# A column broadcast over the rows: four transposes of the repeated column in place of ones by a diagonal tile

**Trace summary.** One profiled execution on the slowest core, in us unless ns is written; L12 is line 12 of the kernel. 1 busy time (PEld: TensorE's weight loads), 2 busy tenths in 40 slices (PEclk: granted clock), 3 DMA queues, 4 the chain that ended last, 5 costly groups with the idle time before them and its releaser, 6 DMA issues.

```text
span 1298.9 us, 23190 instructions
## 1 busy us (share of the span) xinstructions
PE 1193.1 (92%) x8470; PEld 913.9 (70%) x8470; DVE 982.2 (76%) x1940; ACT 830.5 (64%) x1409; POOL 747.9 (58%) x953
## 2 busy tenths in 40 slices
PE   6688999999999999999999999999999999996854
PEld 5568778777777777777776867777777777774531
DVE  3457788887878788787878878787878878785744
ACT  2254777676676777676577767667676766756534
POOL 5147565684756566574656658475556757563311
PEclk9989999999999999999999999999999999997868
DMA  4101001020201011010101102020100102000000
GB/s 111 49 1 50 1 34 34 1 66 1 66 1 50 17 34 33 1 66 2 49 18 34 33 2 66 1 66 1 50 17 13 54 2 66 2 1 17 1 17 17
DMA packets 30768, 37.05 MB, mean 29 GB/s; under 512 B 4672, under 2 KB 22208, under 8 KB 30656
## 3 DMA queue, kind: packets, MB, share of 16 engines
q1 hardware_dynamic: 30656, 35.56, 8.7%
HBM read 27.17 MB, written 8.39 MB: 27 GB/s over the span
## 4 chain that ended last, share of the span: by engine, by line
PE 70%; POOL 18%; DVE 5%; issue 4%; ACT 1%; DMA 1%; POOLq 0%; SPq 0%; DVEq 0%; ACTq 0%
PE PS L800 47%; PE PS L954 9%; PE PS L941 9%; POOL x L347 6%; POOL rstd L342 4%; PE PS L817 3%; POOL sL L357 3%; POOL mask L374 2%; POOL veps L339 1%; POOL nmean L340 1%; DVE attn L744 1%; PE PS L962 1%; DVE stats L602 1%; PE PS L928 1%; DVE x L750 1%
## 5 line engine op out<-in xcount | busy, mean ns | idle before, releaser
L744 DVE TENSOR_TENSOR attn<-PS,adjF 128x1024 f32<-128x1024 f32 x256 | 302.3, 1218 | 38.2 <-PE PS L941 37.8
L538 ACT ACTIVATE attn<-attn 128x1024 f32<-128x1024 f32 x256 | 263.6, 1055 | 96.4 <-DVE attn L744 94.9
L369 POOL TENSOR_TENSOR mask<-adjH,adjL 128x512 f32<-128x512 f32 x64 | 82.2, 1298 | 189.6 <-PE PS L800 189.5
L339 POOL TENSOR_SCALAR veps<-mv 128x2 f32<-128x2 f32 x128 | 32.5, 254 | 234.4 <-DVE mv L606 226.2
L347 POOL TENSOR_SCALAR x<-x,nmean,rstd 128x256 f32<-128x256 f32 x256 | 142.4, 564 | 23.8 <-POOL rstd L342 23.8
L954 PE MATMUL PS<-attn,A 128*32 128x512 f32 x1024 | 135.8, 613 | 3.8 <-ACT attn L538 3.5
L598 DVE TENSOR_TENSOR xTL<-PS,xTH 128x512 fp32r<-128x512 f32 x96 | 65.7, 685 | 91.4 <-ACT xTH L454 63.2
L374 POOL TENSOR_SCALAR mask<-mask 128x512 f32<-128x512 f32 x64 | 124.5, 1946 | 5.6
L800 PE MATMUL PS<-adjH,sH 128*128 128x512 f32 x256 | 106.4, 416 | 9.5 <-DVE adjL L598 8.1
L386 POOL TENSOR_TENSOR adjF<-adjH,adjL 128x512 f32<-128x512 f32 x64 | 82.8, 1294 | 54.4 <-DVE attn L744 54.4
L800 PE MATMUL PS<-adjL,sH 128*128 128x512 f32 x256 | 101.4, 396 | 0.0
(11 more groups left out here) (149 smaller groups left out, 3748.3 us busy)
## 6 DMA issues: line engine op xcount, KB each, us to landing
adjN<-in_adj SPq DMA_DIRECT2D x16, 1024.0 KB, 5.5
x<-in_x SPq DMA_DIRECT2D x16, 512.0 KB, 3.9
out<-x SPq DMA_DIRECT2D x16, 512.0 KB, 2.9
raw<-in_L_gnn_W SPq DMA_DIRECT2D x4, 256.0 KB, 6.9
raw<-in_L_gnn_W SPq DMA_DIRECT2D x1, 512.0 KB, 4.8
raw<-in_L_gnn_Wp SPq DMA_DIRECT2D x2, 128.0 KB, 5.1
bias<-in_L_gnn_b SPq DMA_DIRECT2D x1, 128.0 KB, 4.4
raw<-in_L_gnn_C SPq DMA_DIRECT2D x8, 4.0 KB, 1.6
```

What stands on the lines that cost most here:

```text
L369: pool.tensor_tensor(mask[:, m, :], f32(adjH[p][:, m, :]), f32(adjL[p][:, m, :]), ALU.add)\
L538: act.activation(a[:], a[:], ACT.Tanh).then_inc(act_S.sem, 1)
L744: dve.tensor_tensor(attn[(2 * i + j) % 4][:], PS[:, first:first + 2, :], adjF[:, m:m + 1, :].broadcast_to([P, 2, N]), ALU.mult).then_inc(d ...
```

**Starting point.**

- median of 3 runs: 1292.81 us (1292.68 to 1299.21)
- the profiled execution: 1301.05 us, span 1298.9 us
- mean granted clock of TensorE: 0.971
- PE busy: 1193.1 us, 92%
- DVE busy: 982.2 us, 76%
- ACT busy: 830.5 us, 64%
- POOL busy: 747.9 us, 58%
- chain that ended last: PE 70%, POOL 18%, DVE 5%, issue 4%

**Reference program.**

```python
x = _layernorm(x + _L0_gnn_ref(x, adj, ...))     # three graph convolutions
x = _layernorm(x + _L1_gnn_ref(x, adj, W, a))    # attention
x = _layernorm(x + _L2_gnn_ref(x, adj, W))       # mean over neighbours, two weights
x = _layernorm(x + _L3_gnn_ref(x, adj, Wp, bp, C))  # 8 heads, tanh

def _L1_gnn_ref(hidden_state, adjacent_matrix, W, a):
    Wh = jnp.einsum('bsi,io->bso', hidden_state, W)
    Wh1 = Wh @ a[:OUT_F, :]
    Wh2 = Wh @ a[OUT_F:, :]
    e = Wh1 + jnp.swapaxes(Wh2, 1, 2)
    e = jax.nn.leaky_relu(e, negative_slope=ALPHA)
    attention = jnp.where(adjacent_matrix > 0.5, e, NEG_INF)
    attention = jax.nn.softmax(attention, axis=1)
    h_prime = jnp.einsum('bst,bto->bso', attention, Wh)
    return jax.nn.elu(h_prime)
```

**Patch.** The diagonal tile, its unit `dg` and the tile of ones are gone. Unit `bc` waits for `w1col` itself and does four transposes, one for each column: the column is read as a 128x128 tile by repeating it along the free dimension, so its transpose has the column along the free dimension in all 128 rows. The bank, the place in TensorE's list and all other units stay.

```diff
@@ VectorE's list
-        2.ag0 3.dg 2.n3.0 4.aT0 4.aT1 4.aT2 4.aT3 2.u1 3.m0 3.m1 2.ag1 3.m2 2.n3.1 4.g0.0 3.m3 4.g0.1 3.rs 2.vT0
+        2.ag0 2.n3.0 4.aT0 4.aT1 4.aT2 4.aT3 2.u1 3.m0 3.m1 2.ag1 3.m2 2.n3.1 4.g0.0 3.m3 4.g0.1 3.rs 2.vT0
@@ tiles
-        diag = el[:, 1, :].rearrange("p (t n) -> p t n", t=T)
-        ident, ones = sb("ident", [P, P]), sb("ones", [P, P])
+        ident = sb("ident", [P, P])
@@ GpSimd, once at the start
-            pool.memset(ones[:], 1.0).then_inc(zeroed, 1)
-            pool.wait_ge(zeroed, 4)
+            pool.wait_ge(zeroed, 3)
@@ VectorE
-                elif name == "dg":
-
-                    dve.wait_ge(dve_d.sem, dve_d.at(b, 1))
-                    dve.wait_ge(zeroed, 5)
-                    dve.tensor_tensor(diag, ident[:].rearrange("p (o n) -> p o n", o=1).broadcast_to([P, T, P]),
-                                      w1col[:].rearrange("p (t o) -> p t o", o=1).broadcast_to([P, T, P]), ALU.mult)\
-                        .then_inc(dve_dg.sem, 1)
@@ TensorE
                 elif name == "bc":
 
-                    pe.wait_ge(dve_dg.sem, dve_dg.at(b, 0))
+                    pe.wait_ge(dve_d.sem, dve_d.at(b, 1))
                     free(name, b)
-                    pe.matmul(bank(name), ones[:], diag.rearrange("p t n -> p (t n)"), start=True, stop=True).then_inc(pe_bc.sem, 1)
+                    for t in tt:
+                        last = pe.transpose(bank(name)[:, t * P:(t + 1) * P], w1col[:, t:t + 1].broadcast_to([P, P]), ident[:])
+                    last.then_inc(pe_bc.sem, 1)
```

More of the change, by code:

```diff
@@ L244, in build @@
         dve_mv = {i: signal(f"dve_mv{i}", 2) for i in "1234"}
-        dve_d, dve_dg = signal("dve_d", 2), signal("dve_dg", 1)
+        dve_d = signal("dve_d", 2)
         dve_m, dve_rs, dve_wv = (signal(f"dve_{n}", m) for n, m in (("m", 4), ("rs", 1), ("wv", 2)))
@@ L965, in step @@
                     prepare(name)
-            pe.wait_ge(zeroed, 5)
+            pe.wait_ge(zeroed, 4)
             walk("tensor", step, B)
```

**Effect.** Run time stayed within half a per cent, down by 0.28%.

| | before | changed |
|---|---|---|
| median, 20 runs each | 1296.76 us | 1292.72 us |
| lowest to highest | 1292.53 to 1299.73 us | 1289.88 to 1295.91 us |
| ratio, 95% interval | | 0.9972, [0.9961, 0.9983] |
| the profiled execution | 1301.05 us, span 1298.9 us | 1292.68 us, span 1290.9 us |

The changed kernel is faster by 0.28%: 3.6 us of 1296.8, between 2.2 and 5.1 us by the interval. That lies within 0.5%.

What follows compares the result with a forecast made beforehand. GpSimd's chain up to the third normalization was taken to bound the steady stage. 1292.8 us less 1.2 (first graph's broadcast) less about 0.3 (sixteen times nearly nothing) gave 1291.3 us, range 1286 to 1297.

Steps and rivals of the forecast that it cites:

- GpSimd's own work is unchanged: Steady stage: the chain of waits stays in GpSimd until the third normalization is done; the change leaves that work alone.
- The steady turns keep their length: Steady stage: TensorE's 0.57 us and VectorE's 0.60 us saved lie ahead of the GpSimd wait; gain 0 to 0.1 us per graph.
- TensorE's idle time ahead of the transposes of x3 grows from 1.19 to about 1.8 us: Each steady graph: TensorE, done about 0.57 us sooner, was to wait longer for GpSimd's scaling of x.
- The column reads as fast as a full tile: New transposes: repeated column costs nothing extra; slower case 1.02 us per transpose, about 1323 us; chance of slower 0.06.
- The first graph saves 1.2 us, once: Start: broadcast on the chain falls from 2.04 us to four transposes' 0.85 us, some lost to adjL and xTH.
- If VectorE, not GpSimd, sets the third normalization, 16 times 0.6 us are won: Faster case, every graph: VectorE's missing diagonal tile shortens the turn, giving about 1283 us; chance of faster 0.08.

**Why the time stayed inside the range, and why the gain was not the one that was forecast.**

**The main cause.** The kernel became 3.6 us faster (ratio 0.9972 [0.9961, 0.9983]), and neither the transposes nor the missing diagonal tile is shown to have done it. The change also dropped one instruction of GpSimd, the fill of the tile of ones at the start, and so moved every later one up by one place in GpSimd's stream. With the changed kernel as it is, but that one fill put back (0.2 us, for a tile that nothing reads), the time was that of the kernel before: 1296.46 us, ratio to it 1.0000 [0.9985, 1.0016]. With the kernel before as it was, but the fill moved to VectorE, it was 1293.22 us, ratio 0.9981 [0.9966, 0.9995], most of the gain with none of the change's purpose.

**What the place in the stream does.** Call a turn the time from one graph's transposes of x3 (x after the third normalization, which GpSimd does) to the next graph's, and the seventh turn the one that ends with the seventh set of them; the middle runs from the first steady set to the last but one, and the last stretch is what follows. With the fill on GpSimd, GpSimd stalls twice, 0.29 and 0.47 us, inside the third normalization of the seventh turn. TensorE waits for that normalization in every turn, so the turn takes 74.90 us instead of 74.14 to 74.21; all six profiles of kernels with the fill on GpSimd showed it. Without the fill the stalls fall into other GpSimd work, near 704 and 1056 us, and no turn is longer; both kernels without it showed that. In the seventh turn the idle time of TensorE was 1.93 to 1.95 us instead of 1.16 to 1.20 us, and in three of the six profiles the granted clock fell right behind it, to 0.52 over 3.55 us (the lower level, 1.2 GHz, where it is 1.00, 2.4 GHz, otherwise): 39 products took 10.48 us instead of 8.90. That is 0.75 us always and 1.57 us half of the time, about 1.5 us on average in the middle. The three profiles in which the clock fell also have the longest last stretch, 121.4 to 121.5 us against 117.9 to 119.5 us.

**How much the clock makes of it.** The mean granted clock is on record for far more executions than were profiled. It was 0.969 to 0.971 in the three in which the clock fell and 0.973 or above in the other five. Of all executions of kernels with the fill on GpSimd 55 of 118 had 0.972 or less, of those without it 2 of 32. In the kernel before the executions with the low clock took 1298.35 us (median of 30) and the others 1293.55 us (median of 28). As an estimate from these counts, half of 4.8 us for the rarer low clock and 0.75 us for the stall make 3.2 us of the 3.6 measured. That a shift by one instruction changes how often the clock is low is shown in both directions: 7 of 12 were low with the fill put back, against 2 of 20 of the changed kernel, and 0 of 12 with the fill moved to VectorE, against 30 of 58 of the kernel before. Why the last stretch is longer as well when the clock falls some 590 us ahead of it, no run shows.

**"GpSimd's own work is unchanged."** This is the step that failed. GpSimd's normalizations, low parts and masks are the same, as it says; but the prediction left out that one instruction less at the start moves where the stalls come, and it put nothing on it. The profile before held the sign of it: eleven steady turns of about 74.2 us and among them one of 74.90 and one of 75.76 us, which had not been compared.

**"The steady turns keep their length."** Right for the quiet ones. The prediction put 0 to 0.1 us per graph, and 0.3 us for all of them into its sum; six quiet turns took 445.02 us before and 445.03 us after, so no run shows the 0.3 us. The reason it gave, that GpSimd sets the moment at which x3 can be turned, is borne out by the seventh turn: stalls of 0.76 us in GpSimd made it longer by as much, and TensorE's idle time with it.

**"TensorE's idle time ahead of the transposes of x3 grows from 1.19 to about 1.8 us."** Wrong in place. It stayed 1.19 us. The saved time turned up one wait earlier: the first product of the next graph now waits 0.86 us for the low part of the turned adjacency (adjL), where it waited 0.44 us. The product starts 6.9 us ahead of the transposes in both kernels (647.70 to 654.60, and 652.21 to 659.12). The saving too was 0.42 us and not 0.57. The prediction set 1.02 us of the product of ones, counted in the timeline to its modelled end, against 0.45 us of four transposes, counted in the chain to the start of what follows; both counted to their modelled end it is 1.02 against 0.60 us.

**"The column reads as fast as a full tile."** Right. The transposes of the repeated column have a median of 272 ns, those of x3 and of the adjacency 273 ns. The Trainium skill, page TensorE: Matmul & The Clock Gate, section Part 4: PE-mode transpose, gives about 275 ns for a bf16 one in a kernel's context; the fp32 ones of this trace, at 272 and 273 ns, took as long.

**"The first graph saves 1.2 us, once."** Too high. The broadcast itself gave 0.95 us, 2.04 to 1.09 us: its four transposes were put at the 0.85 us of the four beside them and took 1.09. Of that 0.41 us was left at the next group of products, 11.41 us behind the start of the broadcast before and 11.00 us after, because more of the products between ran at a granted clock of 0.50: twelve took 4.34 us where they had taken 3.89. Whether the whole kernel keeps it can't be said. With the transposes in place and the fill on GpSimd (in every graph with the diagonal tile still made, in the first graph alone, and the changed kernel with the fill put back) the ratios were 1.0006 [0.9987, 1.0024], 0.9999 [0.9983, 1.0016] and 1.0000 [0.9985, 1.0016]; each interval is about 2 us wide on either side and leaves room for it. The start of the kernel before, run twice, reached the first steady transposes of x3 at 137.58 and 132.98 us, so the start alone scatters by several times the term.

**"If VectorE, not GpSimd, sets the third normalization, 16 times 0.6 us are won."** That did not happen. With VectorE's tile left out and the product of ones kept, the quiet turns were 74.11 to 74.20 us, and the ratio 0.9983 [0.9966, 1.0001] excludes the 0.993 that 9.6 us would make. Whether the missing tile helped by 1 or 2 us, or not at all, this ratio leaves open. Only 2 of its 12 executions had a granted clock of 0.972 or less, against 30 of 58 of the kernel before, though the stalls were there; whether that is chance was not tested.

**The number.** 1291.3 us was forecast and 1292.72 us measured, inside 1286 to 1297, and within 0.5% was the outcome given 0.86. But 1.5 us of gain was forecast against 3.6 us measured, most of the 3.6 came by another way than the one forecast, and the two times lie close together only because the first three runs of the kernel before were 4 us below its median of twenty.

**What to carry to other kernels.**

When a change shortens work that has slack, look at what else it moves: here one instruction less at the start of an engine that is on the critical path took two stalls off that path, some 580 us later. To find such a thing, list the length of every turn in both traces before adding up means, and look for the one turn that differs; then look at the granted clock of every execution, since a median over two kinds of them can move by a change in how often each comes. And before a gain of a few tenths of a per cent is put down to the edit that was meant, undo its side effects one at a time, each against the kernel before.

**What the runs showed of the hardware that was not expected.**

- GpSimd stalls of 0.29 and 0.47 us repeat in the same instructions in six profiles of five kernels, though the executions reach them up to 4.6 us apart, and they are gone from there when one instruction is taken from the start of the stream. Stalls of 0.29 us then stand some 125 and 480 us later, far more than one instruction further on, and no run shows why. In the trace an 8 KB transfer on the instruction queue lands within about 1 us of them. The same transfer is there in the changed kernel, in that turn, without a stall, so that loading of instructions causes them is a guess which no run here tested. The Trainium skill, page Runtime: NRT & Kernel Launch, section Instruction fetch mechanics, says that instructions are loaded in blocks and that the cost of crossing a block's boundary is mostly hidden. If that is what the stalls are, the trace shows it not hidden here: 0.76 us in a turn of 74.
- An idle time of TensorE of 1.93 to 1.95 us, in a stretch where it is busy for 97% of the time, was followed by a fall of the granted clock in three profiles of six; one of 1.19 us, which every turn has, was followed by none in the 13 quiet turns of the changed kernel. The fall cost 1.57 us, twice the stall ahead of it. In the other three of the six the same idle time had no fall behind it, so that it is not enough by itself.
- Two executions of one and the same kernel reached the first steady transposes of x3 4.6 us apart, with granted clocks of 0.971 and 0.979 for the whole. Twelve executions of each variant did not suffice to check a term of 1 us in the start of the kernel.
